# Vision tower, first image: wider spread weights, keys' parts in other buffers, first head's rows on two queues, shift rows first

### What does this kernel compute?

```python
h = patches @ W + b, with two class tokens in front        # (8, 3138, 128)
n = layernorm(h)
q, k, v = split_heads(n @ Wqkv.T + bqkv)
q, k = rope(q), rope(k)                                     # turned pairs of components
attn = softmax(einsum('bhqd,bhkd->bhqk', q, k) * 16 ** -0.5)
h = h + merge_heads(attn @ v) @ Wproj.T + bproj
m = layernorm(h)
e = argmax(softmax(mean(m, tokens) @ Wg + bg))              # one expert per image
h = h + gate_e * (m @ We[e] + be[e])
```

### What was edited?

The weights of the spread matmul are broadcast to 128 columns instead of 51. The keys' high parts go to `NUM` (the memory of `XN`) and their low parts to `QA[1]`, so that the keys no longer wait until the queries' parts are copied and stored; the late chunks' intermediates move from `NUM` to the memory of `H`. The copies of the first head's rows to partitions 0 to 63 stay on SyncE's queue, those to partitions 64 to 127 are issued by ScalarE between its activations (for the two late spans of keys both stay on SyncE's). The two shift rows are loaded ahead of the query rows and not after the key rows.

```diff
-        SPREAD_PS = [S[0][0:FK, 0, :], S[2][0:FK, 1, :]]
+        SPREAD_PS = [S[0][:, 0, :], S[2][:, 1, :]]
+        HFLAT = H[:, :, :].rearrange("p t c -> p (t c)")
+        FIRST_PARTS = [[PARTS[:, 0, :], PARTS[:, 1, :]], [NUM, QA[1][:, 0:N]]]
         def late_near(i):
-            return NUM[:, CMAX * (i - LATE):...]
+            return HFLAT[:, CMAX * (i - LATE):...]
...
+        def copy_rows(engine, side, n, arrived, bases):
+            x, y = CHUNKS[QSPAN[n][0]][0], CHUNKS[QSPAN[n][1] - 1][0] + CHUNKS[QSPAN[n][1] - 1][1]
+            for base in bases:
+                for i, at in enumerate(ROWS_AT):
+                    engine.dma_start((QA, KA)[side][0][base + at:base + at + HD, x:y],
+                                     FIRST_PARTS[side][(Q_PARTS, K_PARTS)[side][i]][0:HD, x:y]).then_inc(arrived, 16)
...
@@ SyncE
-            def first_rows(side, n, arrived):
+            def first_rows(side, n, arrived, bases=(0, TILE)):
                 wait_apart(sp, parts_ready, NC * side + QSPAN[n][1], passed)
-                (six copies, bases 0 and TILE)
+                copy_rows(sp, side, n, arrived, bases)
...
             sp.wait_ge(rows_set, 4)
+            for base in (0, TILE):
+                sp.wait_ge(shift_zeroed, 16)
+                sp.dma_start(QA[0][base + SHIFT_AT:base + SHIFT_AT + SHIFT_ROWS, 0:N],
+                             shift_s[0, :, 0:N]).then_inc(first_in, 16)
             for n in range(4):
-                first_rows(0, n, first_in)
+                first_rows(0, n, first_in, (0,))
                 store_span(0, n)
...
             for n in range(2):
-                first_rows(1, n, first_in)
+                first_rows(1, n, first_in, (0,))
...
-            sp.wait_ge(shift_zeroed, 16)
-            for base in (0, TILE):
-                sp.dma_start(QA[0][... shift rows ...], shift_s[0, :, 0:N]).then_inc(first_in, 16)
@@ ScalarE
             for i in range(2 * NC):
                 side = i // NC
                 act.wait_ge(a_issued, 2 * NG + 1 + i + 1)
+                if i == LATE:
+                    act.wait_ge(h_stored, 64)
                 ...
                 nc.scalar.activation(turned_side(i), S[i % 3][:, 1, 0:CHUNKS[i % NC][1]], ACT.Identity,
                                      bias=BQK[:, 2 + side:3 + side]).then_inc(side_ready, 1)
+                for n, (c0, c1) in enumerate(QSPAN):
+                    for sd in range(2):
+                        if NC * sd + c1 == min(i - 1, LATE) and (i < LATE + 2) and NC * sd + c1 <= LATE:
+                            if (sd, n) == (0, 0):
+                                act.wait_ge(rows_set, 4)
+                            wait_apart(act, parts_ready, NC * sd + c1, passed)
+                            copy_rows(act, sd, n, first_in, (TILE,))
@@ VectorE
-                nc.vector.tensor_tensor(XR[:, x:x + w], XS[:, x:x + w], SPREAD_PS[g % 2][:, 0:w], ALU.mult
+                nc.vector.tensor_tensor(XR[:, x:x + w], XS[:, x:x + w], SPREAD_PS[g % 2][0:FK, 0:w], ALU.mult
...
-                    hi, lo = PARTS[:, 0, x:x + w], PARTS[:, 1, x:x + w]
-                    if side == 1 and x == 0:
-                        dve.wait_ge(qk_stored, 128)
-                        dve.wait_ge(first_in, 16 * 6 * 4)
+                    hi, lo = (part[:, x:x + w] for part in FIRST_PARTS[side])
+                    if i == NC + 1:
+                        dve.wait_ge(rows_set, 4)
+                    rest = lo.bitcast(F32R) if side else lo
...
-                    nc.vector.tensor_tensor(lo, near, hi, ALU.subtract).then_inc(parts_ready, 1)
+                    nc.vector.tensor_tensor(rest, near, hi, ALU.subtract).then_inc(parts_ready, 1)
@@ TensorE
-                                        ident[TILE:TILE + FK, TILE + t:TILE + t + 1].to_broadcast([FK, FK]), RT_ROWS,
+                                        ident[TILE:TILE + FK, TILE + t:TILE + t + 1].to_broadcast([FK, P]), RT_ROWS,
```

More of the change, by code:

```diff
@@ L298, in vit_tower @@
         WECT_PS, FOLD_PS, ROWS_PS, BOUND_PS = S[0][:, 0, 0:FK], S[1][0:FK, 0, 0:3 * C], S[0][0:NT, 1, 0:P], S[1][0:1, 1, :]
-        SPREAD_PS = [S[0][0:FK, 0, :], S[2][0:FK, 1, :]]
+        SPREAD_PS = [S[0][:, 0, :], S[2][:, 1, :]]
         LATE = 2 * NC - 3
+        HFLAT = H[:, :, :].rearrange("p t c -> p (t c)")
+        FIRST_PARTS = [[PARTS[:, 0, :], PARTS[:, 1, :]], [NUM, QA[1][:, 0:N]]]
         def late_near(i):
-            return NUM[:, CMAX * (i - LATE):CMAX * (i - LATE) + CHUNKS[i % NC][1]]
+            return HFLAT[:, CMAX * (i - LATE):CMAX * (i - LATE) + CHUNKS[i % NC][1]]
         def turned_side(i):
             if i >= LATE:
-                return NUM[:, CMAX * (i - LATE + 3):CMAX * (i - LATE + 3) + CHUNKS[i % NC][1]]
+                return HFLAT[:, CMAX * (i - LATE + 3):CMAX * (i - LATE + 3) + CHUNKS[i % NC][1]]
             return E[:, CMAX * (i % 3):CMAX * (i % 3) + CHUNKS[i % NC][1]]
@@ L338, in vit_tower @@
         first_in = sem("first_in")
+        shift_in = sem("shift_in")
         keys_late = [sem(f"keys_late{i}") for i in range(2)]
@@ L564, in store_span @@
                 for p in range(PARTS_):
-                    sp.dma_start(qk_s[0, side, p, :, x:y], PARTS[:, p, x:y]).then_inc(qk_stored, 16)
-            def first_rows(side, n, arrived):
+                    sp.dma_start(qk_s[0, side, p, :, x:y], FIRST_PARTS[side][p][:, x:y]).then_inc(qk_stored, 16)
+            def first_rows(side, n, arrived, bases=(0, TILE)):
                 wait_apart(sp, parts_ready, NC * side + QSPAN[n][1], passed)
-                x, y = CHUNKS[QSPAN[n][0]][0], CHUNKS[QSPAN[n][1] - 1][0] + CHUNKS[QSPAN[n][1] - 1][1]
-                for base in (0, TILE):
-                    for i, at in enumerate(ROWS_AT):
-                        sp.dma_start((QA, KA)[side][0][base + at:base + at + HD, x:y],
-                                     PARTS[0:HD, (Q_PARTS, K_PARTS)[side][i], x:y]).then_inc(arrived, 16)
+                copy_rows(sp, side, n, arrived, bases)
             def late_keys():
@@ L598, in _ @@
                 late_keys()
+                wait_apart(sp, first_in, 16 * (6 * 4 + 6 * 2 + 2), passed)
                 find_maxima(0)
-            sp.wait_ge(shift_zeroed, 16)
-            for base in (0, TILE):
-                sp.dma_start(QA[0][base + SHIFT_AT:base + SHIFT_AT + SHIFT_ROWS, 0:N],
-                             shift_s[0, :, 0:N]).then_inc(first_in, 16)
+                for base in (0, TILE):
+                    sp.dma_start(QA[0][base + SHIFT_AT:base + SHIFT_AT + SHIFT_ROWS, 0:N],
+                                 shift_s[0, :, 0:N]).then_inc(shift_in, 16)
             with sp.If(needed < 1):
@@ L1385, in _ @@
                 maxima(0)
+                wait_apart(pe, shift_in, 32, passed)
             pe.wait_ge(side_ready, 2 * NC)
```

### Where does the old version spend its time?

One profiled execution on the slowest core, in us unless ns is written; L12 is line 12 of the kernel. 1 busy time (PEld: TensorE's weight loads), 2 busy tenths in 40 slices (PEclk: granted clock), 3 DMA queues, 4 the chain that ended last, 5 costly groups with the idle time before them and its releaser, 6 DMA issues.

```text
span 4750.7 us, 109396 instructions
## 1 busy us (share of the span) xinstructions
PE 4552.9 (96%) x44812; PEld 2274.9 (48%) x44812; DVE 1182.9 (25%) x2712; ACT 4561.3 (96%) x5055; POOL 77.5 (2%) x90
## 2 busy tenths in 40 slices
PE   5999999999999999999999999999999999999994
PEld 3454444554445444454445544455444554444442
DVE  5113001242013511144012430133301342001314
ACT  2999999999999999999999999999999999999992
POOL 2000000000000000000000000000000000000000
PEclk6999999999999999999999999999999999999996
DMA  5433333443244333443235333253233343243122
GB/s 150 82 65 91 51 52 64 109 90 51 51 86 111 66 59 59 101 88 76 53 59 118 75 71 58 57 114 95 41 67 72 100 92 51 44 81 66 29 40 64
DMA packets 135100, 350.38 MB, mean 74 GB/s; under 512 B 22885, under 2 KB 95391, under 8 KB 121055
## 3 DMA queue, kind: packets, MB, share of 16 engines
q1 hardware_dynamic: 134556, 343.01, 35.4%
HBM read 221.74 MB, written 118.77 MB: 72 GB/s over the span
## 4 chain that ended last, share of the span: by engine, by line
PE 45%; ACT 44%; issue 9%; DVE 2%; DMA 1%; SPq 1%; DVEq 0%; ACTq 0%
ACT E L759 44%; PE PO L1310 22%; PE S L1287 18%; PE PO L1223 2%; PE PO L1200 1%; PE PO L1193 1%; PE PO L1190 0%; PE S L1350 0%; SPq L573 0%; DVE PARTS L1100 0%; DVE STATS L799 0%; DMA DX<-r_scratch 0%; PE S L1235 0%; DVE XN L824 0%; DVE E L1099 0%
## 5 line engine op out<-in xcount | busy, mean ns | idle before, releaser
L759 ACT ACTIVATE E<-S 128x1008 f32<-128x1008 f32 x4992 | 4536.3, 1067 | 20.9 <-PE S L1287 15.4
L1310 PE MATMUL PO<-E,VX 128*32 128x393 f32 (+4 forms) x27136 | 2462.3, 480 | 0.0
L1287 PE MATMUL S<-QA,KA 50*128 50x504 f32 (+29 forms) x13120 | 2116.5, 396 | 90.4 <-ACT E L759 43.5
L1287 PEld LDWEIGHTS S<-QA,KA 50*128 50x128 f32 x13120 | 1215.8, 182 | 1320.2 <-ACT E L759 1178.5
L1310 PEld LDWEIGHTS PO<-E,VX 128*32 128x32 f32 x27136 | 825.1, 109 | 928.1 <-issue 437.4
L1013 DVE COPY OB<-PO 128x393 f32<-128x393 f32 x128 | 72.7, 568 | 1081.7 <-PE PO L1310 1076.7
L864 DVE TENSOR_TENSOR VRES<-PO,BV 128x512 f32<-128x512 f32 (+1 forms) x56 | 35.4, 634 | 485.2 <-PE PO L1193 485.2
L1006 DVE SCALAR_TENSOR_TENSOR VRES<-PO,gcol,VRES 128x512 f32<-128x512 f32 (+1 forms) x56 | 38.6, 693 | 447.2 <-PE PO L1223 446.9
L842 DVE COPY H<-PO 128x512 f32<-128x512 f32 (+1 forms) x49 | 31.1, 634 | 441.6 <-PE PO L1190 441.6
L983 DVE TENSOR_TENSOR VRES<-PO,H 128x512 f32<-128x512 f32 (+1 forms) x56 | 35.4, 633 | 413.2 <-PE PO L1223 413.1
L878 DVE TENSOR_SCALAR QB<-PO,BQK 128x448 f32<-128x448 f32 (+1 forms) x98 | 67.1, 685 | 258.4 <-PE PO L1200 258.4
(11 more groups left out here) (138 smaller groups left out, 1082.7 us busy)
## 6 DMA issues: line engine op xcount, KB each, us to landing
QA<-qk_scratch SPq DMA_DIRECT2D x378, 196.1 KB
KA<-qk_scratch SPq DMA_DIRECT2D x378, 196.1 KB
qk_scratch<-PARTS SPq DMA_DIRECT2D x96, 448.0 KB, 3.0
o_scratch<-OB SPq DMA_DIRECT2D x128, 196.5 KB, 2.1
v_scratch<-VRES SPq DMA_DIRECT2D x32, 400.0 KB, 2.4
VH<-v_scratch SPq DMA_DIRECT2D x64, 200.0 KB, 3.0
DX<-r_scratch SPq DMA_DIRECT2D x48, 196.5 KB
XN<-o_scratch SPq DMA_DIRECT2D x48, 196.5 KB
```

The costliest lines, as they stand in the source:

```text
L759: nc.scalar.activation(E[:, at:at + UW].rearrange("p (n w) -> p n w", w=BW), S[u % SLOTS][:, :, 0:BW], ACT.Exp, scale=SCALE).then_inc(prob ...
L1287: last = nc.tensor.matmul(S[u % SLOTS][0:r, n, at:at + w], KA[par][rows_, kt * P:kt * P + r].bitcast(F32R), QA[par][rows_, q0:q0 + w].bitc ...
L1310: last = nc.tensor.matmul(PO[half][32 * j:32 * j + 32, to:to + c1 - c0], VX[par][0:r, kt, :], E[0:r, c0 % EW:c0 % EW + c1 - c0], start=kt ...
```

### How long did it take before?

| what | value |
|---|---|
| median of 3 runs | 4754.26 us |
| profiled execution, its own time | 4752.44 us |
| its span | 4750.7 us |
| PE busy | 4552.9 us (96%) |
| ACT busy | 4561.3 us (96%) |
| DVE busy | 1182.9 us (25%) |
| ACT L759 (exponentials), 4992 of them | 4536.3 us, 1067 ns each |
| idle of ACT just ahead of L759, in all | 20.9 us |
| first exponential starts (timeline) | 108.32 us |
| mean granted TensorE clock | 0.983 |

### What happened to the run time?

The kernel now needs 0.58% less time.

| | before | after |
|---|---|---|
| median | 4753.2 us (6 runs, 4751.27 to 4754.54) | 4725.37 us (6 runs, 4725.08 to 4727.05) |
| profiled execution, its own time | 4752.44 us | 4727.05 us |
| its span | 4750.7 us | 4725.3 us |
| first exponential starts | 108.32 us | 81.87 us |
| from there to the end of the span | 4642.4 us | 4643.4 us |

The ratio is 0.9942, with a 95% interval of 0.9931 to 0.9953: 27.8 us less, where 20.2 were predicted. The profiled execution after is the slowest of its six runs, so the traces show 25.4 us of it; the other 2.4 us lie between profiled executions and medians, and no trace places them. The 25.4 us are placed: the first exponential starts 26.45 us earlier, and what follows takes 1 us longer than before.

What follows compares the result with a forecast made beforehand. The front ahead of the first exponential was taken as bound by TensorE up to 54.7 us, then by VectorE. 6.5 + 3 + 9.2 + 2.5 - 1 = 20.2 us saved gave 4734 us, between 4727 and 4741.

Steps and rivals of the forecast that it cites:

- the price of a pair: Spread and value matmul in turn, before 54.7 us: 0.93 us at equal width for 1.31, saving 6.5 us over 17 pairs.
- The clock: Same TensorE stretch, granted 0.50: dense pairs may bring 2.4 GHz earlier, up to 6 us more, counted as 3 us.
- VectorE's wait: Behind the TensorE stretch, VectorE's wait for the queries' stores goes away: 9.2 us saved.
- The tail: Last low part to landing of shift rows, 6.9 us: half the 4.4 us of issues changes queue; 2.5 us saved.
- ScalarE's issues: Row copies issued by ScalarE hold up some activations, mostly hidden in VectorE's 3 us a chunk; 1 us charged.
- The main attention: From the first exponential on: keeps its own pace, so the whole loses what the front loses.
- The way to a slower time: Altered transfers and buffers stretch steady attention: 5 ns on each of 4992 exponentials, 25 us, 4759 us; slower given 0.02.
- value stage: Stretch up to 54.7 us set by TensorE: 6.5 us from the pairs and 3 us from the clock.

### Why was the prediction wrong, and where it was right?

The main cause of the 27.8 us is the spread matmul: with 128 weight columns, as many as the value matmul taken in turn with it, it runs side by side with that one. With that alone the kernel took 4736.8 us, 17.2 us less than the 4753.9 us beside it, well over half of the whole.

**The step that failed** was the price of a pair of one spread and one value matmul: "At equal width I expect 0.93 us", and the 6.5 us that followed from it. I built that price from two lone value matmuls, one behind the other, and so left out that the two could overlap. But the spread reads partitions 64 to 114 and the value matmul 0 to 50, and once both use all 128 columns they start 0.01 us apart and a pair costs 0.43 us, at the same 1.2 GHz at which it had cost 1.31. Moving the spread to partitions 0 to 50, at 128 columns still, brought the pair to 0.85 us and the time to 4736.4 us, 11.0 us above the kernel after. So my reason for the old price, weights that alternate between two widths, was real but only half: width removes 0.46 us of a pair, the halves of the rows another 0.42. Seventeen pairs make 7.8 and 7.1 us, and in the trace they took 15.0 us less where 6.5 were counted.

By the Trainium skill, "TensorEngine Tiling (Array Packing)", section Key Properties, changing the tiling mode, not just the tile, drains TensorE, and different tiles can work in parallel. The traces agree with both: the gap of 0.22 to 0.35 us ahead of the weight loads at each switch is gone with equal width, on the same rows too, and the two matmuls start together once their rows differ. That an output of 51 columns puts the matmul in another mode is my reading of the page; no run here shows it apart from the width.

**The clock** was counted with 3 us, on the thought that dense pairs raise it. It did rise earlier, at about 35 us in place of about 60, but dense pairs were not enough: with the pairs one behind the other on one half of the rows, without a gap, it stayed at 0.50 until nearly 50 us, and only side by side did it rise at 35. What it gave is small, since the pairs were nearly done by then and VectorE, 1.97 of 2 us busy from 36 to 38 us, set the pace: the value matmuls behind the pairs took 2.4 us in place of 3.7, so 1.3 us of the 3. Together the stage gave 16.1 us in the trace where pair and clock had 9.5 in the sum. That difference of 6.6 us is the miss, 8.5 too little for the pairs and 1.7 too much for the clock, less 0.1 us by which the pairs began later.

**VectorE's wait** of 9.2 us was right. It is gone from the trace; with the keys' parts back in the queries' buffer 8.7 us of it return, and the time is 4735.7 us, 10.3 us above the kernel after.

**The tail** was put at 2.5 us less and gave 1.0 (7.1 to 6.1 us). Half of the issues did leave the queue, but the last copy then took 4.4 us to land. With all copies on one queue it landed in 2.3 us behind a later issue, and the tail was 6.5 us. With the keys' stores held back until all rows had landed it was 5.3 us, so 0.8 us of the missing 1.5 are lost to the stores. Why the last copy still took 3.7 us there, with two queues and no stores beside it, stays open.

**ScalarE's issues** of row copies were charged with 1 us and cost nothing on balance: from the last value matmul to the last low part of the first scores both kernels, with the copies on two queues and on one, need 36.5 us. A late activation does hold VectorE up for 0.8 us with two queues, but VectorE is busy 0.9 us less in that stretch.

**The main attention** kept its pace, as assumed: 4642.4 us before and 4643.4 us after, from the first exponential to the end. The way to a slower time (5 ns on each exponential) is not in the trace, where their mean is 1063 ns against 1067.

The sum by stages in us saved, predicted and measured in the trace: value stage 9.5 and 16.1; wait 9.2 and 9.2; tail 2.5 and 1.0; issues -1 and 0.1.

### What carries over to other kernels?

Before costing two small matmuls taken in turn, look at the rows and at the columns that each uses: on separate halves of the partitions and with the same number of weight columns the pair cost one matmul, with 51 against 128 columns it cost three (0.43 and 1.31 us). Padding the weights of a matmul whose extra output rows nobody reads cost next to nothing here: eight spreads in a row took 3.75 us with 128 columns and 3.62 us with 51. And a saving of 1 us just ahead of a stage that starts at a low clock can be lost in when the clock rises, as 1.4 us were here in one trace; judge it by the trace of the stage, not by the median alone.

### What did the runs show of the hardware?

- Two float32 matmuls of 51 rows by 128 columns, on partitions 0 to 50 and 64 to 114, ran in the time of one (0.43 us for both at a granted clock of 0.50), and 0.85 us for both on the same partitions. With 51 and 128 weight columns in turn, on different partitions, they took 1.31 us.
- A TensorE that was busy without a gap from 28.8 to 47 us on partitions 0 to 50 alone stayed at 1.2 GHz throughout. With the same work on both halves, from 28.7 us on, it was granted 2.4 GHz at about 35 us; the spread widened alone shows the same (0.63 in the window 34 to 36 us).
- Behind the first scores the granted clock stays at 0.50 for 6.5 to 13.0 us, in seven kernels with the same attention. In that stretch the exponentials starve: 2.3 to 3.4 us busy in 4 in the two kernels whose windows are shown. Between those two, 12 us of it differ by 1.7 us of exponentials.
- The last of six row copies landed 4.4 us behind the start of its issue from two queues with the stores behind it, 3.7 us from two queues with the stores held back, and 2.3 us from one queue.
